# Decoder block on one core: the self output product of a row moves from slot 1 to slot 0 of the next row, and cross-key chunks from slot 0 to slots 1 and 2

**Profiler page.** One profiled execution on the slowest core, in us unless ns is written; L12 is line 12 of the kernel. 1 busy time (PEld: TensorE's weight loads), 2 busy tenths in 40 slices (PEclk: granted clock), 3 DMA queues, 4 the chain that ended last, 5 costly groups with the idle time before them and its releaser, 6 DMA issues.

```text
span 811.8 us, 14855 instructions
## 1 busy us (share of the span) xinstructions
PE 765.1 (94%) x4440; PEld 627.5 (77%) x4440; DVE 554.5 (68%) x1995; ACT 433.8 (53%) x1456; POOL 379.9 (47%) x431
## 2 busy tenths in 40 slices
PE   6779899999998888999999999999999999999887
PEld 5667777777776756888888888888888888888773
DVE  5757556655654667776676676677677776777787
ACT  3776767767766843354444444444443543444642
POOL 4563454454554427554554454455455455544200
PEclk9999999999999999999999999999999999999999
DMA  7883322432431141312112112112012112100002
GB/s 246 243 195 118 119 82 80 133 94 81 129 98 62 52 130 41 103 33 86 40 40 79 40 40 82 37 39 92 27 40 92 31 35 92 40 1 15 1 1 104
DMA packets 64703, 62.75 MB, mean 77 GB/s; under 512 B 4689, under 2 KB 50913, under 8 KB 64625
## 3 DMA queue, kind: packets, MB, share of 16 engines
q1 hardware_dynamic: 64144, 60.67, 24.7%
q0 software_dynamic: 480, 1.14, 0.5%
HBM read 46.06 MB, written 15.73 MB: 76 GB/s over the span
## 4 chain that ended last, share of the span: by engine, by line
PE 74%; DVE 8%; ACT 7%; DMA 4%; issue 3%; SPq 2%; POOL 1%; ACTq 0%; DVEq 0%
PE bank L1315 10%; PE bank L1317 9%; PE bank L1316 9%; PE bank L1644 7%; PE bank L1648 7%; PE bank L1645 7%; PE bank L1584 7%; PE bank L1323 5%; ACT exps L621 4%; PE bank L1429 3%; PE bank L1677 2%; PE bank L1675 2%; PE bank L1674 2%; SPq L329 1%; DMA q_stack<-q_split 1%
## 5 line engine op out<-in xcount | busy, mean ns | idle before, releaser
L488 POOL TENSOR_TENSOR probs<-exps,rsums 128x256 f32<-128x256 f32 x256 | 161.9, 646 | 154.5 <-DVE rsums L926 149.5
L621 ACT ACTIVATE exps<-neg_scores,neg_max 128x128 f32<-128x128 f32 x512 | 199.3, 393 | 26.8 <-DVE neg_max L918 25.7
L839 ACT CAST pT_h<-bank 128x512 fp32r<-128x512 f32 x64 | 37.4, 584 | 136.9 <-PE bank L1323 136.9
L1315 PE MATMUL bank<-xn2T_l,wq_h 128*128 128x512 f32 x256 | 105.4, 412 | 1.5 <-DVE X L998 0.8
L1644 PE MATMUL bank<-wo_l,oT_h 128*128 128x512 f32 x256 | 100.4, 392 | 0.3 <-issue 0.3
L1317 PE MATMUL bank<-xn2T_h,wq_l 128*128 128x512 f32 x256 | 100.1, 391 | 0.0
L1316 PE MATMUL bank<-xn2T_h,wq_h 128*128 128x512 f32 x256 | 99.8, 390 | 0.0
L1645 PE MATMUL bank<-wo_h,oT_h 128*128 128x512 f32 x256 | 99.7, 389 | 0.0
L843 ACT CAST oT_h<-bank 128x512 fp32r<-128x512 f32 x64 | 37.7, 589 | 114.6 <-PE bank L1677 114.6
L621 ACT ACTIVATION_READ_ACCUMULATOR exps<-neg_scores,neg_max 128x1 f32 x512 | 97.4, 190 | 0.0
L554 POOL TENSOR_TENSOR Q<-ra,rb 128x512 f32<-128x512 f32 x64 | 83.8, 1310 | 17.8 <-DVE rb L1130 17.8
(11 more groups left out here) (171 smaller groups left out, 1675.4 us busy)
## 6 DMA issues: line engine op xcount, KB each, us to landing
ring<-in_L_xattn_Wq SPq DMA_DIRECT2D x32, 256.0 KB, 2.8
ring<-in_L_xattn_Wo SPq DMA_DIRECT2D x32, 256.0 KB, 2.6
q_stack<-q_split SPq DMA_DIRECT2D x48, 128.0 KB, 2.7
k_cross<-kxT SPq DMA_DIRECT2D x8, 512.0 KB, 3.2
v_cross<-vx SPq DMA_DIRECT2D x8, 512.0 KB, 2.9
k_g<-k_cross SPq DMA_DIRECT2D x8, 512.0 KB, 4.0
v_in<-v_cross SPq DMA_DIRECT2D x8, 512.0 KB, 5.5
X<-in_x SPq DMA_DIRECT2D x8, 256.0 KB, 6.9
```

The costliest lines, as they stand in the source:

```text
L488: nc.gpsimd.tensor_tensor(probs[:, i, h], exps[:, i, h], rsums[:, i, h].unsqueeze(2).to_broadcast([P, UH // 2, P]), ALU.mult)\
L621: last = nc.scalar.activation(exps[:, i, h, :], neg_scores[:, i, h, :], ACT.Exp, bias=neg_max[:, i, h:h + 1], scale=-1.0, accum_out=sums[: ...
L1315: nc.tensor.matmul(ps, a_h, b_l, start=(first and t == 0), stop=False)
```

**Starting point.**

| | before |
|---|---|
| median of 3 runs | 815.79 us (815.52 to 816.49) |
| profiled execution, own time | 813.68 us |
| its span in the trace | 811.8 us |
| mean granted TensorE clock | 0.991 |
| PE busy | 765.1 us (94%) |
| DVE busy | 554.5 us (68%) |
| ACT busy | 433.8 us (53%) |
| POOL busy | 379.9 us (47%) |
| output product, 64 passes | 592 ns each |

**Task.**

```
x = x + self_attention(layernorm(x))           # 32 heads of 16, 8 key/value heads, causal, rope
x = x + cross_attention(layernorm(x), ctx)     # 32 heads of 128, 8 key/value heads, rope, mask
x = x + routed_ffn(layernorm(x))               # softmax over 64, top 8

# self attention, per row
q, k, v = rope(xn @ Wq), rope(xn @ Wk), xn @ Wv
attn = softmax(causal(q k^T / 4));  ctx = attn v;  x += ctx @ Wo

# keys and values of the cross attention, from the context, per row
k = rope(ctx @ Wk_x);  v = ctx @ Wv_x
```

**Patch.** The output product of the row before is issued in slot 0, after two products of the next row (rows 1 to 6) or after two chunks of the cross keys (row 7). The cross keys' first half, four chunks of three matmuls, moves: in rows 1 to 6 from two chunks in slot 0 and two in slot 2 to three in slot 1 and one in slot 2; in row 7 from four in slot 0 to two in slot 0 and two in slot 1. Orders of the other engines are unchanged.

```diff
@@ self_slot, rows 0 to 6 @@
                 if u == 0 and r:
                     make_kv(r + 1)
-                    make_kx(r, 0, range(0, 2))
+                    self_output(r - 1)
                 if u == 1 and r:
-                    self_output(r - 1)
+                    make_kx(r, 0, range(0, 3))
                 if u == (2 if r else 0):
                     turn_k(r + 1)
                     turn_q(r + 1)
                 if u == 2 and r:
-                    make_kx(r, 0, range(2, EC))
+                    make_kx(r, 0, range(3, EC))
@@ last_row_slot, row 7 @@
                 if u == 0:
-                    make_kx(r, 0)
+                    make_kx(r, 0, range(0, 2))
+                    self_output(r - 1)
                 if u == 1:
-                    self_output(r - 1)
+                    make_kx(r, 0, range(2, EC))
```

**After the run.**

| | before | after |
|---|---|---|
| median, seven runs each side by side | 815.52 us | 820.91 us |
| lowest to highest | 812.86 to 818.68 | 817.54 to 821.68 |
| profiled execution, own time | 813.68 | 821.68 |
| its span | 811.8 | 819.9 |
| mean granted TensorE clock | 0.991 | 0.987 |

What follows compares the result with a forecast made beforehand. The prediction took TensorE to set the pace in the self attention rows. Its terms, 2.85 (rows 3 to 5) + 1.1 (rows 1, 2, 6) + 1.3 (row 7), gave 5.2 us slower, 821.0 us; it predicted 820.8 us, range 816.5 to 824.5.

Steps and rivals of the forecast that it cites:

- TensorE sets the pace: Self attention rows: TensorE busy 29.1 to 29.5 of every 30 us; slot 0 grows 2.06 us, slots 1, 2 shrink 1.37, 0.69.
- X is ready late behind the reciprocals: Slots 1 and 2: addition to X done 0.69 us later, value product starts at about 138.7 against 137.73 us.
- The next row's key and query copies start later: Rows 3 to 5: copies start 0.95 us later and end last, so the whole 0.95 is lost, 2.85 us in three rows.
- Rows 1, 2 and 6 lose 0.25 to 0.5 us each: Self attention rows 1, 2 and 6: a loss of 0.25 to 0.5 us each, taken as 1.1 us together.
- Row 7: the cross-key turn goes ahead of the addition: Last row: VectorE turns cross keys before reciprocal and addition; value product starts 1.8 us late, 1.3 counted for slack in later slots.
- The other side: Seven rows: X ready in time, copies have slack, each gains 0.3 us, 813.8 us; faster by over 0.2% given 0.12.

**Why the prediction was right, and where its parts were not.**

The kernel became 5.1 us slower (820.91 us against 815.52, ratio 1.0063, 1.0038 to 1.0087); forecast was 820.8 us, from a sum of 5.2 us. The total and the direction were right, but the path of the largest term was not, and that the total comes this close is in part luck: one term was too large and another too small.

**Main cause.** In rows 1 to 6 the third chunk of the cross keys' first half moved from behind slot 2's turn of the next row's self keys and queries to ahead of it. With that chunk alone moved, and the output product left where it was, the kernel took 819.62 us against 815.63, ratio 1.0062 (1.0035 to 1.0088). Behind the turn ScalarE copies the turned keys and queries before it starts the next exponentials; VectorE's reciprocals wait for these, and its next mask and its rotation of the cross keys stand behind them; GpSimd then sums the rotated keys, and slot 4 transposes the sum. From the turn to that sum it took 6.63 to 6.70 us in row 3 of all eight traces, wherever the chunk stood, and TensorE had 6.79 us of work to cover it. Without 0.69 us of that work it waits about 0.55 us in slot 4 of each of the rows 2 to 6, and in row 1, where it had waited 0.75 us before, 1.43: in all 4.2 us for the cross keys' sum from 60 to 290 us, against 0.8 before. All four kernels with one chunk behind the turn have these 4.2 us, and none of the others has more than 0.8.

**Second cause.** VectorE adds the product to X too late for the product's early end to be of use, and TensorE's waits for X rose from 1.4 to 3.8 us. In rows 1 to 6, 1.0 us of this: the product in slot 0 pushes slot 1's scores back by 2.06 us, and the addition stands behind the reciprocals that hang on them. In row 7, 1.4 us: the cross keys' product ends in slot 1, and the addition stands behind their turn. With the addition moved ahead of the reciprocals, and in the last row ahead of the cross-key turn, the wait was gone and the kernel took 818.59 us against 814.99, ratio 1.0040 instead of 1.0063. With that and the third chunk put back it took 815.55 against 815.63, ratio 1.0020 (0.9993 to 1.0046). So the two together explain the loss as far as these runs resolve it: up to 3.8 us is left open by that last interval, but its trace needs 148.05 us from slot 0 of row 2 to slot 7 of row 6, as before (148.17), though slot 1's scores still come 2.05 us late. The intervals are too wide to split 5.1 us between the two; the traces put 3.4 us on the cross keys' sum and 2.4 on X.

Point by point:

- *TensorE sets the pace; slot 0 grows by 2.06 us, slots 1 and 2 shrink by 1.37 and 0.69.* Right. In row 3, slot 1's transposes came 2.04 us later than the row's start and slot 2's 0.67.
- *X is ready late behind the reciprocals, and the value product starts 0.95 us later instead of gaining 0.3.* Right, a little large: 0.83 us. The addition followed the second reciprocal at once, and took 0.67 us.
- *The next row's key and query copies start later by the same time and end last in rows 3 to 5, so that the scores of slot 6 wait and 2.85 us are lost there.* This is the step that failed. The delay of the turns was right, and that it would not be made up; the way was another. The wait that the scores had for `q_stack` in row 3, 0.63 us before, disappeared, and TensorE's waits for it were 1.0 us in all against 1.2. They vary from 1.2 to 2.1 us between two executions of the same rows 1 to 6, but no trace shows the 2.85 us more. The delay was collected two slots earlier, at the cross keys' sum, which hangs on the same turns and had a slack of 0.11 to 0.15 us in rows 2 to 6. The forecast had no term for it, though the trace before showed this wait once, with 0.75 us in row 1. Rows 3 to 5 lost 0.26, 1.11 and 0.81 us, 2.2 instead of 2.85; in another execution of the same rows as before these three took 1.0 us longer, so the 2.2 is rough.
- *Rows 1, 2 and 6 lose 0.25 to 0.5 us each.* Too small: rows 2 and 6 lost 0.79 and 0.76; row 1 can't be read. Rows 2 and 6 had no wait for a copy before, but the new wait for the cross keys' sum is alike in rows 2 to 6. The errors of this term and of the one before it partly cancelled.
- *Row 7: the cross-key turn goes ahead of the addition, 1.8 us late, 1.3 counted.* The mechanism was right. The wait for X was 1.59 us against 0.20, 1.4 more; 0.9 of it were left at the last addition, less than the 1.3 counted. With the change in row 7 alone the kernel took 817.42 against 814.99, ratio 1.0024 (1.0000 to 1.0048).
- *The other side: the copies have slack and each row gains its 0.3 us.* The gain exists but not in this order. With the product left in slot 1, one cross-key chunk behind it there and three behind slot 2's turns, the kernel took 812.50 against 814.99, ratio 0.9957 (0.9932 to 0.9983).

In row 3 of after the product was done at 136.0, yet VectorE didn't take the addition ahead of the reciprocals: the second started at 138.91, the addition behind it at 139.00. The Trainium skill, page "PSUM — Partial Sum Buffer", section "Engine vs sequencer instructions", says in a sentence: "ScalarE/VectorE/GpSimdE queues are strict FIFO." The trace agrees: the second reciprocal sat 0.60 us for the exponentials with the addition ready behind it.

**What to carry to other kernels.**

When work is moved from one side of an operation to the other on the engine that sets the pace, price what hangs on that operation, not only the operation: here ScalarE, VectorE and GpSimd followed it for 6.63 us under 6.79 us of cover. A chain that ends just in time shows no wait in the profile, so for each later meeting point take the time from the moved operation to it along both ways and look for the smallest difference. A wait that shows in one row alone, as here 0.75 us in row 1, where the chain takes 7.52 us, is a hint that the same chain may be close in the others. And moving a producer earlier gives nothing while its consumer stands in another engine's order behind something that the same move makes late; move the consumer too, or leave both.

**What the runs showed of the hardware.**

The granted clock of TensorE differed between executions of the same work. Row 1 is the same code in the kernel before and in the one with row 7 alone changed; it took 34.41 us where the clock fell near its end (0.89 from 84 to 99 us) and 33.39 where it stayed at 1.00. Three stretches at the start of row 7, first of the kernel before, then of the one with row 7 alone changed (us; busy us and instructions of PE, PEld, DVE, ACT, POOL; granted clock; DMA share; GB/s):

```profile
247.00:250.00 3.00, 1.63 (x24) 1.01 (x22) 1.81 (x12) 2.31 (x11) 1.78 (x3) 1.00 0.17 49
250.00:253.00 3.00, 2.05 (x7) 1.67 (x8) 1.76 (x11) 3.00 (x13) 1.25 (x3) 0.79 0.43 175
253.00:256.00 3.00, 3.00 (x13) 2.50 (x12) 0.36 (x2) 0.33 (x3) 0.84 (x2) 0.65 0.00 0
```

```profile
247.00:250.00 3.00, 1.67 (x25) 1.05 (x22) 1.83 (x12) 2.32 (x11) 1.77 (x3) 1.00 0.18 56
250.00:253.00 3.00, 2.02 (x8) 1.55 (x9) 1.76 (x11) 3.00 (x13) 1.24 (x3) 1.00 0.43 175
253.00:256.00 3.00, 3.00 (x10) 1.32 (x8) 0.17 (x1) 0.36 (x3) 0.87 (x2) 1.00 0.00 0
```

TensorE had been idle alike in both: it had waited 2.17 us for a VectorE operation until 250.95, and was busy 1.6 and 2.0 of 3 us. In the first the clock fell to a mean of 0.79 and 0.65, and from 252.6 to 254.6 us it was 0.50, the 1.2 GHz level; in the second it stayed at 1.00, the 2.4 GHz level. From slot 7 of row 6 to slot 2 of row 7 the first took 13.13 us (246.59 to 259.72), the second 11.54 (246.63 to 258.17), with the same matmuls in another order. The order isn't the reason: after took 13.11 us, and the kernel that differs from it by VectorE's addition alone 11.56. In six of the eight traces the clock fell here and the stretch took 13.10 to 13.16 us; in two it stayed, and the stretch took 11.54 and 11.56. The means between the levels are mixtures: at 253.4 us the key chunks' matmuls of before start 0.43 us apart, at 261.4 us 0.23 us. The Trainium skill, page "TensorE: Matmul & The Clock Gate", section 'Part 1: The HAM clock gate (the "warmup" mystery)', says that this clock gate grants half or full rate and nothing between; the 0.50 and the two spacings, 0.43 against 0.23 us, agree with it.

The times of one kernel spread with the clock. Of 30 executions of before, the eight with a mean clock of 0.987 or less took 815.2 to 819.5 us, and the four with 0.993 or more took 812.0 to 813.6. So one trace can be off against another by 2 us at its end, and the waits of each trace were a better witness than the spans.
